# A quantised feed-forward: rounding, bounding and the bf16 write in two VectorE passes in place of three

## The chip, the cores and the metric

The program runs on one core of a Trainium2 chip. The metric is device time in microseconds (us) of one execution, taken as the median of several.

## The reference

A decoder of four layers works on `x` of 2 x 512 rows by 128. Each layer adds a self-attention, a cross-attention and a feed-forward of a different kind to `x`, each behind a layer norm. The change touches the third layer's feed-forward alone, in which rows and weights are brought to a few levels and multiplied as such:

```python
def _weight_quant(w):
    scale = 1.0 / jnp.clip(jnp.mean(jnp.abs(w)), 1e-05)
    wq = jnp.clip(jnp.round(w * scale), -1.0, 1.0) / scale
    return w + jax.lax.stop_gradient(wq - w)

def _act_quant(x):
    scale = 127.0 / jnp.clip(jnp.max(jnp.abs(x), axis=-1, keepdims=True), 1e-05)
    xq = jnp.clip(jnp.round(x * scale), -128.0, 127.0) / scale
    return x + jax.lax.stop_gradient(xq - x)

def _bitlinear(x, w):
    return jnp.einsum('bsi,oi->bso', _act_quant(x), _weight_quant(w))
gate = jax.nn.silu(_bitlinear(x, w_gate))
up = _bitlinear(x, w_up)
return _bitlinear(gate * up, w_down)
```

Here `x` is 1024 rows of 128, `gate` and `up` are 512 wide. The weights' levels (`core.wq`, bf16) and their means are made in an earlier stage.

## The kernel before

The twelve parts of the decoder are twelve stages, one after another, each a block in which all engines start together behind a barrier and that ends when all of them are done. Within a stage every engine runs its own instructions in the order in which the program writes them, and engines wait for one another on semaphores. Nothing is scheduled by a planner.

The stage in question is `quantised_feed_forward`. The 1024 rows are 8 tiles of 128 rows (`TILES`), 4 to each half of the batch (`TPB`). In its own order:

- `norm_vector` and `norm_gpsimd` make the normed rows `x_normed`; the 6 calls of `keep_busy` on TensorE have nothing to do with the result.
- `scales` (L1885 on) takes the largest absolute value of each row (L1886) and from it the factors 127/max (`scale`) and max/127 (`unit`).
- `quantise` (L1892 to L1899) brings values to whole numbers from -128 to 127 in bf16. It is called once for each half of the batch on 4 tiles of 128 values (`x_round` to `xq`), and once for each pair of tiles on 2 tiles of 512 values (`h` to `hq`). Adding the constant `MAGIC` (1.5 x 2^23) in f32 rounds to a whole number, and subtracting it gives that number back.
- TensorE transposes the 8 tiles of `xq` (L1939), ScalarE copies each half from PSUM (`xqT`, L1964), and TensorE multiplies tile after tile with the gate and the up weights (L1947).
- For each tile ScalarE takes the silu of the gate (L1969), and VectorE multiplies it with the up values (L1992) into `h`. After each second tile VectorE runs `scales` and `quantise` on the pair.
- `down` on TensorE transposes `hq` of a tile (L1911), waits for ScalarE's copy (L1921), and multiplies with the down weights (L1915); `output` on VectorE (L1925, L1927) adds the result to `x`. `earlier_pair(t)` puts down, copy and output of tiles 0 and 1 behind tile 3, of 2 and 3 behind tile 5, of 4 and 5 behind tile 7; 6 and 7 come at the end.

On VectorE a result that the next instruction reads is handed on through a semaphore, the `Chain`: `link(...)` issues an instruction that raises `dve_chain` at its end, and makes the engine wait for that before it goes on; `link.begin` issues without the wait. The first pass of `quantise` is issued with `begin` and waited for once (`link.finish`). The semaphore `ready` is what TensorE waits for.

Of the kernel before, what the change touches and what calls it, by code (L numbers as in the profile page):

```python
# [15 lines left out]
ALU = mybir.AluOpType  # L16
# [18 lines left out]
MAGIC = 12582912.0  # L35
# [1818 lines left out]
def quantised_feed_forward(core):  # L1854
# [10 lines left out]
    with ExitStack() as ctx:  # L1865
# [25 lines left out]

        def quantise(dve, link, scale, src, rounded_at, dst, ready):  # L1892

            tiles = src.shape[1]
            for t in range(tiles):
                link.begin(dve.tensor_scalar(rounded_at[:, t], src[:, t], scale[:, t:t + 1], MAGIC, ALU.mult, ALU.add))
            link.finish()
            link(dve.tensor_scalar(rounded_at, rounded_at, -MAGIC, 127.0, ALU.add, ALU.min))
            dve.tensor_scalar(dst, rounded_at, -128.0, None, ALU.max).then_inc(ready.handle, tiles)  # L1899

        def earlier_pair(t):

# [27 lines left out]
        with nc.Block() as block:  # L1930
# [45 lines left out]
            @block.vector  # L1976
            def _(dve):
                link = Chain(dve, chain)
                norm_vector(core, dve)
                xn_done = core.sig("ln_xn")  # L1980
                dve.wait_ge(xn_done.handle, xn_done.at(TILES))
                scales(dve, link, x_top[:, :], x_scale[:, :], x_unit[:, :], core.xn[:, :, :])
                for b in range(BATCH):
                    tiles = slice(b * TPB, (b + 1) * TPB)
                    quantise(dve, link, x_scale[:, tiles], core.xn[:, tiles, :], x_round[:, tiles, :],
                             xq[:, tiles, :], xq_ready)
                dve.tensor_scalar(x_gate[:, :], x_unit[:, :], means[:, 0:1], None, ALU.mult)\
                   .then_inc(x_gate_ready.handle, 1)
                link(dve.tensor_scalar(x_up[:, :], x_unit[:, :], means[:, 1:2], None, ALU.mult))
                for t in range(TILES):  # L1990
                    dve.wait_ge(gate_ready.handle, gate_ready.at(t + 1))
                    dve.scalar_tensor_tensor(h[:, t, :], core.bank[3 + 2 * (t % 2)], x_up[:, t:t + 1],  # L1992
                                             gate[:, t, :], ALU.mult, ALU.mult).then_inc(gu_read.handle, 1)
                    if t % 2 == 1:
                        pair = slice(t - 1, t + 1)
                        dve.wait_ge(gu_read.handle, gu_read.at(t + 1))
                        scales(dve, link, h_top[:, pair], h_scale[:, pair], h_unit[:, pair], h[:, pair, :])
                        quantise(dve, link, h_scale[:, pair], h[:, pair, :], h[:, pair, :], hq[:, pair, :], hq_ready)
                        for before in earlier_pair(t):
                            output(dve, link, before)  # L2000
                for t in (TILES - 2, TILES - 1):
                    output(dve, link, t)
                count[0] = link.count
# [835 lines left out]
```

## Time and profile before

| what | value |
|---|---|
| median of 3 runs | 1008.86 us (1004.7 to 1009.34) |
| the profiled execution | 1009.46 us |
| its span, from first to last instruction | 1007.7 us |
| its mean granted TensorE clock | 0.861 of full speed |
| the stage in question, by the timeline | from about 668.5 to 712.5 us of the span |

The span is 1.76 us shorter than the execution's own time: that is what lies around the instructions. Times in the profile count from the span's start. PE is TensorE's matmul, PEld its weight load, DVE VectorE, ACT ScalarE, POOL GpSimd. In a timeline an instruction's start is followed by its duration, and in brackets at the end by how long the engine had sat idle before it and whose work ended the wait.

### The profile page before, as it was taken

How to read it: one execution, taken by the hardware profiler on the slowest of the kernel's cores; microseconds unless marked ns; L12 is line 12 of the kernel's file. 1: busy time of each engine (PE TensorE's matmuls, PEld its weight loads, DVE VectorE, ACT ScalarE, POOL GpSimd, SP SyncE). 2: the span in 40 equal slices, each digit the busy share in tenths (PEclk: the TensorE clock that was granted, in tenths of full speed). 3: DMA queues.
4: the chain of work that ended last, by engine and by line, in shares of the span. 5: the costliest groups of instructions: out<-in, count | busy, mean ns of one | idle time of the engine just before them, and what ended most of it. 6: DMA issues, size and time to landing. Idle time of an engine off the chain costs nothing. (4 is left out here: it accounts for less than half of the span.)

```text
span 1007.7 us, 14790 instructions
## 1 busy us (share of the span) xinstructions
PE 769.3 (76%) x5228; PEld 463.0 (46%) x5228; DVE 578.3 (57%) x1424; ACT 444.8 (44%) x671; POOL 368.0 (37%) x742
## 2 busy tenths in 40 slices
PE   4799777799568878999988888765779977457760
PEld 2545364644332245667762222352444544347660
DVE  6978336510584167211158988378688837637772
ACT  3277613231147733322232877524237743137751
POOL 5467336200355531000042232120347633278572
PEclk9699978899788998999995999975769999757885
DMA  8330000000014001111001300000014000437632
GB/s 292 108 98 31 2 1 0 1 1 0 1 32 127 32 1 43 32 43 42 10 17 48 108 19 1 1 1 1 17 48 121 7 2 0 137 81 153 186 100 78
DMA packets 33630, 50.83 MB, mean 50 GB/s; under 512 B 4181, under 2 KB 22869, under 8 KB 33305
## 3 DMA queue, kind: packets, MB, share of 16 engines
q1 hardware_dynamic: 31576, 45.87, 14.8%
q0 software_dynamic: 1984, 4.07, 2.1%
q8 instruction: 39, 0.64, 0.3%
q14 instruction: 31, 0.25, 0.1%
HBM read 37.41 MB, written 12.52 MB: 50 GB/s over the span
## 5 line engine op out<-in xcount | busy, mean ns | idle before, releaser
L744 ACT ACTIVATE l_attn_probs<-psum 128x1024 f32<-128x1024 f32 (+3 forms) x256 | 189.9, 789 | 66.7 <-PE psum L685 66.0
L845 DVE TENSOR_REDUCE l_attn_maxes<-psum 128x1 f32<-128x512 f32 (+2 forms) x320 | 183.4, 630 | 36.6 <-PE psum L665 22.6
L702 PE MATMUL psum<-l_attn_probs,l_attn_v_now 128*32 128x512 f32 (+3 forms) x1024 | 110.4, 504 | 12.1 <-POOL l_attn_probs L566 9.0
L661 PE MATMUL psum<-heads_kT,heads_qT 64*128 64x512 bf16 (+3 forms) x384 | 103.5, 357 | 20.3 <-DVE l_attn_maxes L845 14.6
L138 POOL TENSOR_TENSOR rstd<-var_eps,minus_half 128x4 f32<-128x4 f32 x24 | 24.7, 1027 | 248.6 <-DVE var_eps L124 248.6
L566 POOL TENSOR_SCALAR_AFFINE_SELECT l_attn_probs<-l_attn_probs 128x256 f32<-128x256 f32 x192 | 79.9, 424 | 80.6 <-ACT l_attn_probs L744 78.3
L145 PE MATMUL psum<-constants 128*128 128x256 f32 x184 | 60.6, 496 | 32.5 <-PEq L1560 11.6
L685 PE MATMUL psum<-l_attn_q2T,heads_kT 64*128 64x512 bf16 (+3 forms) x384 | 68.8, 345 | 8.5 <-ACT l_attn_q2T L798 4.2
L163 ACT COPY x_normed_T<-psum 128x512 f32<-128x512 f32 x24 | 13.7, 587 | 117.8 <-PE psum L153 117.7
L145 PEld LDWEIGHTS psum<-constants 128*128 128x128 f32 x184 | 45.6, 257 | 43.3 <-issue 34.4
L1757 ACT ACTIVATE l_ffn_hT<-psum 128x1024 f32<-128x1024 f32 x32 | 32.7, 1023 | 67.8 <-PE psum L1735 67.8
L1765 DVE SCALAR_TENSOR_TENSOR l_ffn_acc<-psum,l_ffn_gates,l_ffn_acc 128x128 f32<-128x128 f32 x64 | 18.0, 344 | 77.3 <-PE psum L1748 77.3
L1735 PE MATMUL psum<-x_normed_T,l_ffn_w 128*128 128x512 f32 x128 | 59.0, 617 | 0.9 <-DVE l_ffn_probs L1821 0.9
L1748 PEld LDWEIGHTS psum<-l_ffn_w,l_ffn_hT 128*128 128x128 f32 x512 | 58.2, 192 | 2.9 <-issue 2.9
L1748 PE MATMUL psum<-l_ffn_w,l_ffn_hT 128*128 128x128 f32 x512 | 58.4, 275 | 0.0
L685 PEld LDWEIGHTS psum<-l_attn_q2T,heads_kT 64*128 64x128 bf16 x384 | 19.3, 94 | 77.0 <-ACT l_attn_probs L744 39.8
L661 PEld LDWEIGHTS psum<-heads_kT,heads_qT 64*128 64x128 bf16 x384 | 31.4, 97 | 48.8 <-DVE l_attn_maxes L845 39.7
L665 PEld LDWEIGHTS psum<-ident_halves_bf,mask_halves_bf 64*128 64x128 bf16 x512 | 39.6, 101 | 18.0 <-issue 5.0
L665 PE MATMUL psum<-ident_halves_bf,mask_halves_bf 64*128 64x64 bf16 x512 | 46.2, 199 | 0.0
L2174 PE MATMUL psum<-l_ffn_xT,l_ffn_w_up 128*128 128x128 f32 x248 | 41.0, 334 | 6.3 <-DMA l_ffn_w_up<-in_l_up 4.3
L2158 POOL DMA_INDIRECT l_ffn_answers<-l_ffn_block_x,l_ffn_target_at x31 | 38.4, 1237 | 19.9 <-DVE l_ffn_block_x L2295 12.0
L2174 PEld LDWEIGHTS psum<-l_ffn_xT,l_ffn_w_up 128*128 128x128 f32 x248 | 38.8, 246 | 8.3 <-issue 4.7
(341 smaller groups left out, 1462.9 us busy)
## 6 DMA issues: line engine op xcount, KB each, us to landing
l_ffn_w_up<-in_l_up SPq DMA_DIRECT2D x31, 256.0 KB
l_attn_stacks<-l_attn_split SPq DMA_DIRECT2D x24, 192.0 KB, 2.9
heads_qT<-l_attn_stacks SPq DMA_DIRECT2D x24, 192.0 KB
heads_kT<-l_attn_stacks SPq DMA_DIRECT2D x24, 192.0 KB
l_ffn_w<-in_l_w SPq DMA_DIRECT2D x16, 256.0 KB, 3.0
l_ffn_w_down<-in_l_down SPq DMA_DIRECT2D x31, 129.0 KB, 2.9
l_attn_stacks<-l_attn_split SPq DMA_DIRECT2D x24, 128.0 KB, 2.6
constants<-in_consts SPq DMA_DIRECT2D x1, 1686.0 KB, 6.7
```

What stands on the lines that cost most here:

```text
L145: pe.matmul(core.bank[7][:, 0:BANK // 2], core.ident, core.const["mask_halves"], start=True, stop=True)
L566: pool.affine_select(at, at, [[0, 2], [1, P]], ALU.is_ge, 0.0, base=0, channel_multiplier=-1)\
L661: last = pe.matmul(out, heads_of(qT, g, h // 2, half)[:, qt * P:(qt + 1) * P], heads_of(kT, g, h // 2, half)[:, 0:width], start=True, stop ...
L665: last = pe.matmul(out[:, at:at + STACK], core.mask_halves[rows_of(half), part, :], core.ident_halves[rows_of(half), :], start=False, stop ...
L685: last = pe.matmul(core.bank[2 + 2 * (u % 2) + half][:, 0:SEQ - q_from], heads_of(kT, g, pair, half)[:, kt * P:(kt + 1) * P], queries[:, q ...
L702: last = pe.matmul(core.bank[6][32 * h:32 * h + 32, q_from:SEQ], v_now[g % 2][:, kt, h, :], probs[(g * TPB + kt) % 3][:, h, q_from:SEQ], s ...
L744: act.activation(probs[(g * TPB + kt) % 3][:, 2 * pair:2 * pair + 2, q_from:SEQ], core.psum[:, b0:b0 + 2, 0:SEQ - q_from], ACT.Square if S ...
L845: dve.tensor_reduce(maxes[g % 2][:, qt, heads[0]:heads[-1] + 1:2], ring_bank(item)[:, 0:len(heads) * width].rearrange("p (h w) -> p h w", ...
L1735: last = pe.matmul(core.bank[2 + 2 * (c % 2) + b], w1[p][:, c * P:(c + 1) * P], core.xnT[:, b * SEQ:(b + 1) * SEQ], start=True, stop=True)
L1748: last = pe.matmul(core.bank[6 + b][:, t * P:(t + 1) * P], hT[p][:, c, at:at + P], w2[p][:, c * D:(c + 1) * D], start=c == 0, stop=c == C - 1)
L2158: pool.indirect_dma_start(answers, bass.IndirectOffsetOnAxis(ap=target_at[:, j:j + 1], axis=0), block_x[:, j, :], None).then_inc(spread_ou ...
L2174: last = pe.matmul(products(bank)[:, chunk(i, c)], w_up[:, up_at(s) + i, at:at + P], xT[s % 2][:, i * P:(i + 1) * P], start=True, stop=True)
```

## The change

In `quantise` the second pass, which subtracted `MAGIC` and bounded from above, wrote f32 in place and was waited for; a third pass bounded from below and wrote bf16. Now the second pass writes bf16 to `dst` and raises `ready`, and the bound from below is gone: the factor is 127 over the row's largest absolute value, so a scaled value does not go below -127. The first pass and `scales` are as they were.

```diff
 def quantise(dve, link, scale, src, rounded_at, dst, ready):
     tiles = src.shape[1]
     for t in range(tiles):
         link.begin(dve.tensor_scalar(rounded_at[:, t], src[:, t], scale[:, t:t + 1], MAGIC, ALU.mult, ALU.add))
     link.finish()
-    link(dve.tensor_scalar(rounded_at, rounded_at, -MAGIC, 127.0, ALU.add, ALU.min))
-    dve.tensor_scalar(dst, rounded_at, -128.0, None, ALU.max).then_inc(ready.handle, tiles)
+    dve.tensor_scalar(dst, rounded_at, -MAGIC, 127.0, ALU.add, ALU.min).then_inc(ready.handle, tiles)
```

On VectorE, this is where the two halves of the rows are brought to levels, as a difference between before and the change (the lines of the changed file are one or two further on). Each row is a group of like instructions in issue order.

```order
-L1896 TENSOR_SCALAR l_ffn_x_round<-x_normed,l_ffn_x_scale 128x128 x4
-L1898 TENSOR_SCALAR l_ffn_x_round<-l_ffn_x_round 128x512
-L1899 TENSOR_SCALAR l_ffn_xq<-l_ffn_x_round 128x512
-L1896 TENSOR_SCALAR l_ffn_x_round<-x_normed,l_ffn_x_scale 128x128 x4
-L1898 TENSOR_SCALAR l_ffn_x_round<-l_ffn_x_round 128x512
-L1899 TENSOR_SCALAR l_ffn_xq<-l_ffn_x_round 128x512
+L1898 TENSOR_SCALAR l_ffn_x_round<-x_normed,l_ffn_x_scale 128x128 x4
+L1900 TENSOR_SCALAR l_ffn_xq<-l_ffn_x_round 128x512
+L1898 TENSOR_SCALAR l_ffn_x_round<-x_normed,l_ffn_x_scale 128x128 x4
+L1900 TENSOR_SCALAR l_ffn_xq<-l_ffn_x_round 128x512
```

One instruction of 512 values is gone from each of the two calls, and nothing has changed places. In the four calls on pairs of tiles one instruction of 1024 values is gone from each, here from the first, which is followed by the next pair's products:

```order
-L1896 TENSOR_SCALAR l_ffn_h<-l_ffn_h,l_ffn_h_scale 128x512 x2
-L1898 TENSOR_SCALAR l_ffn_h<-l_ffn_h 128x1024
-L1899 TENSOR_SCALAR l_ffn_hq<-l_ffn_h 128x1024
-L1992 SCALAR_TENSOR_TENSOR l_ffn_h<-psum,l_ffn_x_up,l_ffn_gate 128x512 x2
+L1898 TENSOR_SCALAR l_ffn_h<-l_ffn_h,l_ffn_h_scale 128x512 x2
+L1900 TENSOR_SCALAR l_ffn_hq<-l_ffn_h 128x1024
+L1993 SCALAR_TENSOR_TENSOR l_ffn_h<-psum,l_ffn_x_up,l_ffn_gate 128x512 x2
```

Six instructions and six waits on `dve_chain` fewer in all; the other engines issue what they issued before, in the same order.

## Rows read from the trace of the kernel before

**Rows 1.** The page: span, and busy time and share of each engine

```profile
span 1007.7 us, 14790 instructions
PE 769.3 (76%) x5228; PEld 463.0 (46%) x5228; DVE 578.3 (57%) x1424; ACT 444.8 (44%) x671; POOL 368.0 (37%) x742
```

**Rows 2.** Windows: bounds, length; busy PE, PEld, DVE, ACT, POOL; clock, DMA share, GB/s

```profile
668.50:682.60 14.10, 8.13 (x32) 5.45 (x32) 10.11 (x45) 4.26 (x7) 2.05 (x2) 0.74 0.00 1
682.60:712.50 29.90, 14.23 (x76) 7.28 (x76) 25.38 (x60) 9.34 (x15) 0.00 (x0) 0.50 0.00 1
```

**Rows 3.** Timeline of VectorE, the two halves of the rows

```profile
676.51 0.43 DVE L1898 TENSOR_SCALAR l_ffn_x_round<-l_ffn_x_round 128x512 f32<-128x512 f32 x1
677.06 0.43 DVE L1899 TENSOR_SCALAR l_ffn_xq<-l_ffn_x_round 128x512 bf16<-128x512 f32 x1
677.40 0.87 DVE L1896 TENSOR_SCALAR l_ffn_x_round<-x_normed,l_ffn_x_scale 128x128 f32<-128x128 f32 x4
...
678.30 0.43 DVE L1898 TENSOR_SCALAR l_ffn_x_round<-l_ffn_x_round 128x512 f32<-128x512 f32 x1
678.84 0.43 DVE L1899 TENSOR_SCALAR l_ffn_xq<-l_ffn_x_round 128x512 bf16<-128x512 f32 x1
```

**Rows 4.** Timeline of all engines behind the second half's levels

```profile
679.33 0.40 PE L1939 MATMUL psum<-ident_bf,l_ffn_xq 128*128 128x128 bf16 x4 [1.39 <-DVE l_ffn_xq L1899]
...
679.56 1.78 PE L1947 MATMUL psum<-l_ffn_wq,l_ffn_xqT 128*128 128x512 bf16 x4
...
680.57 1.28 ACT L1969 ACT_TABLE_LOAD   x1 [0.23 <-PE psum L1947]
...
682.66 1.41 DVE L1992 SCALAR_TENSOR_TENSOR l_ffn_h<-psum,l_ffn_x_up,l_ffn_gate 128x512 f32<-128x512 f32 x2 [3.12 <-ACT l_ffn_gate L1969]
```

**Rows 5.** Timeline of VectorE, the first two of the four pairs

```profile
686.95 0.69 DVE L1898 TENSOR_SCALAR l_ffn_h<-l_ffn_h 128x1024 f32<-128x1024 f32 x1
687.75 0.69 DVE L1899 TENSOR_SCALAR l_ffn_hq<-l_ffn_h 128x1024 bf16<-128x1024 f32 x1
688.36 1.40 DVE L1992 SCALAR_TENSOR_TENSOR l_ffn_h<-psum,l_ffn_x_up,l_ffn_gate 128x512 f32<-128x512 f32 x2
...
692.64 0.69 DVE L1898 TENSOR_SCALAR l_ffn_h<-l_ffn_h 128x1024 f32<-128x1024 f32 x1
693.45 0.69 DVE L1899 TENSOR_SCALAR l_ffn_hq<-l_ffn_h 128x1024 bf16<-128x1024 f32 x1
...
695.07 1.40 DVE L1992 SCALAR_TENSOR_TENSOR l_ffn_h<-psum,l_ffn_x_up,l_ffn_gate 128x512 f32<-128x512 f32 x2
```

**Rows 6.** Timeline of TensorE and ScalarE, first pair's levels to the third pair's gates

```profile
688.50 0.61 PE L1911 MATMUL psum<-ident_bf,l_ffn_hq 128*128 128x128 bf16 x4 [3.08 <-DVE l_ffn_hq L1899]
...
691.90 1.92 PE L1947 MATMUL psum<-l_ffn_wq,l_ffn_xqT 128*128 128x512 bf16 x4
...
693.86 0.69 ACT L1969 ACTIVATE l_ffn_gate<-psum,l_ffn_x_gate 128x512 f32<-128x512 f32 x1 [0.17 <-PE psum L1947]
```

**Rows 7.** Timeline: the stage's end and the next stage's start

```profile
708.21 0.59 PE L1911 MATMUL psum<-ident_bf,l_ffn_hq 128*128 128x128 bf16 x4 [3.13 <-DVE x_resid L1927]
...
711.90 0.35 DVE L1927 SCALAR_TENSOR_TENSOR x_resid<-psum,l_ffn_h_unit,x_resid 128x128 f32<-128x128 f32 x1 [1.24 <-PE psum L1915]
712.57 0.87 DVE L119 BATCH_NORM_STATS2 bn_stats<-x_resid 128x6 f32<-128x128 f32 x4 [0.32 <-PEq L1930]
```

**Rows 8.** Groups by line and form, VectorE: count, busy us, mean ns, idle before

```profile
L1886 DVE TENSOR_REDUCE l_ffn_h_top<-l_ffn_h 128x2 f32<-128x1024 f32 x4 | 4.9, 1220 | 0.1
L1899 DVE TENSOR_SCALAR l_ffn_hq<-l_ffn_h 128x1024 bf16<-128x1024 f32 x4 | 2.8, 695 | 0.4
L1898 DVE TENSOR_SCALAR l_ffn_h<-l_ffn_h 128x1024 f32<-128x1024 f32 x4 | 2.8, 694 | 0.1
```

**Rows 9.** Windows in the next stage, columns as in rows 2

```profile
717.30:727.40 10.10, 7.86 (x33) 4.69 (x31) 5.18 (x13) 5.98 (x19) 2.74 (x10) 1.00 0.00 2
738.00:754.50 16.50, 12.98 (x105) 7.32 (x103) 13.73 (x22) 4.80 (x6) 4.56 (x14) 0.50 0.14 49
```

## The prediction

> **What bounds the kernel now.** I began with the page. Over the whole span TensorE is busiest with 76%, VectorE has 57% [rows 1]. Those are averages over twelve stages behind barriers, so they don't say what six VectorE instructions are worth; that is read in their own stage. The windows show it: up to the first product of gate and up, VectorE is busy 10.1 of 14.1 us, and from there to the stage's end 25.4 of 29.9 us, while TensorE has 14.2 us and ScalarE 9.3 us [rows 2]. The reader is to see an engine that is nearly full beside two that are half empty.
>
> A busy engine need not be the path, so I went on to the timeline, with one question: who waits for the levels that `quantise` writes? In the part on rows, TensorE's second four transposes wait for the second `xq` (idle 1.39 us, ended by L1899), its gate and up products follow at 679.56, ScalarE, which has waited for them, loads a table at 680.57 for 1.28 us and goes on to the silus, and VectorE, idle for 3.12 us, takes up the first silu at 682.66 [rows 4]. That is one chain without a gap of its own: what comes earlier at `xq` comes earlier at L1992. In the part on pairs, VectorE runs from 682.66 to the start of its last waits without a bracket: L1992 of the next pair starts at 688.36, before L1899 has ended at 687.75 + 0.69 = 688.44 [rows 5]. At the end TensorE's transposes wait 3.13 us for VectorE [rows 7], and two trips through down and output follow. VectorE's own order sets the stage's length, except for the trip through TensorE and ScalarE in the middle and the tail.
>
> **What is removed, step by step.** In each call the instruction L1898 goes, with the wait behind it. L1899 becomes an instruction with two arithmetic steps in place of one.
>
> *Rows, two calls.* What one removed pass costs on the path is the time from its start to the start of the next, since what stood behind it moves up to its place: 677.06 - 676.51 = 0.55 us and 678.84 - 678.30 = 0.54 us [rows 3]. Of that 0.43 us is duration and about 0.12 us the wait's hand-over. Both calls stand on the chain, as the second `xq` can't start before the first is done. Together 1.09 us.
>
> *Pairs, four calls.* 687.75 - 686.95 = 0.80 us, and 693.45 - 692.64 = 0.81 us [rows 5]; the other two calls in the timeline read 0.80 and 0.81 too. Together 3.22 us.
>
> *The new second pass.* The trace has no instruction with two steps from f32 to bf16. Its nearest rows enclose it: two steps, f32 to f32, 694 ns; one step, f32 to bf16, 695 ns [rows 8]. Neither the number of steps nor the type of the output changes anything at this size, so I take 695 ns and no added cost. At 512 values both read 0.43 us [rows 3]. The bound below: it can't be much cheaper, as neither half-way form is. The bound above: an instruction that goes through its 1024 values as slowly as the row maximum does, 1220 ns [rows 8]; that is the rival of the half rate below.
>
> *What might eat it.* No transfer and no GpSimd work lies in the pairs' stretch (GpSimd 0.00 us, DMA share 0.00 [rows 2]), so none can come to stand in the way. What can is the trip that brings the gates of the next pair. The third pair's gates come from this chain: levels of the first pair at 688.44, transposes at 688.50, copies and down products, gate and up products at 691.90, the second silu from 693.86 to 694.55 [rows 6]. VectorE takes up that pair at 695.07 and its second tile half of 1.40 us later, about 695.75 [rows 5]. With the change that silu comes 0.80 us earlier (it hangs on the first pair's levels), VectorE 1.60 us earlier (two calls): needed at 694.15, there at 693.75. So 0.4 us of cover is left, and the saving does not turn into a wait. The same reckoning in the timeline leaves more for the second pair, whose gates hang on no levels of `h`, and twice as much for the fourth. All of the 3.22 us go through to the last transposes, and the tail behind them (708.21 to 712.25) moves as a whole [rows 7]. The next stage starts 0.32 us behind the last engine's branch, as before.
>
> *The sum.* 1.09 + 3.22 = 4.31 us. Against the profiled execution's own time of 1009.46 us (span 1007.7 us) that is 1005.15 us. The median of the runs shown lies 0.6 us lower, at 1008.86 us, and the same sum against it gives 1004.55 us. That is 0.43% of the time. About 0.5%, some 5 us, is what a measurement of this kernel can tell from no change, so a true gain of this size most likely reads as "within 0.5%".
>
> *A rule that gives another sum.* The rows say that a pass that is waited for costs more than its successor's start without a wait: L1898 to L1899 takes 0.80 us, L1899 to L1992 only 688.36 - 687.75 = 0.61 us, and for 512 values 0.55 against 677.40 - 677.06 = 0.34 us [rows 3, 5]. If the wait were free, a removed pass would be worth only 0.61 and 0.34 us, and the sum 4 x 0.61 + 2 x 0.34 = 3.12 us. The Trainium skill, VectorE: DVE Perf Modes, section The DRAIN you can't avoid, has measured eight copies with and without a semaphore after each and found the same total: by it a semaphore between two VectorE instructions costs nothing extra. By that rule the time would be 1008.86 - 3.12 = 1005.7 us. Here the trace disagrees with it by about 0.2 us for each wait, and I go with the trace.
>
> **The rivals.**
>
> *The new pass runs at half the rate.* Then a pair's call saves 0.80 - (1.220 - 0.694) = 0.27 us, and a call on rows about 0.545 - 0.26 = 0.28 us: 1.1 + 0.6 = 1.7 us, 1007.2 us. Against it speak both neighbours of the form [rows 8]; for it only that the form itself is in no row. It would have to be slower still, above 1.5 us for 1024 values, to cost more than it replaces. Chance 0.07.
>
> *The wait is worth less than its row.* The gap of 0.1 us behind L1898 may in part belong to the read of what was just written, and the new second pass is also handed something just written. Then the saving is nearer 3.1 us, 1005.7 us. Against it: that first hand-over, L1896 to L1898, stays as it was. Chance 0.07.
>
> *TensorE's clock falls otherwise in the stages behind, to the bad side.* This is the rival on the other side. All of the pairs' stretch runs at a granted clock of 0.50, that is 1.2 GHz; at 717.3 to 727.4 it is 1.00, 2.4 GHz, and at 738 to 754.5 it is 0.50 again, although TensorE has work in 13.0 of 16.5 us there [rows 2, 9]. When the clock falls and rises is not fixed to a place of the program. If the shift of all later work by 4.3 us brings one more such stretch, its price is at most half of the 13.0 us, 6.5 us: 1004.55 + 6.5 = 1011.0 us, slower than before. It decides from 4.3 us of lost clock on, about two thirds of one such stretch. For it: the three runs of one and the same program lie 4.6 us apart. Against it: three of the four times known, with the profiled one, lie within 0.6 us. Chance 0.09. The Trainium skill, TensorE: Matmul & The Clock Gate, Part 1, says that the number of slow matmuls at a start differs from run to run of one kernel.
>
> *The same to the good side.* At 679.56 TensorE's first gate and up products take 1.78 us for four, 0.445 us each, nearly the 1.92 us of four at the low clock [rows 4, 6], while this part's mean clock is 0.74 [rows 2]; coming 1.09 us earlier, the two for tile 0 may still find the high clock and save up to half of their 0.89 us. And the run at 1004.7 us shows that the program can be 4 us below its median. With such luck 1000.5 us. Chance 0.11.
>
> **How the numbers follow.** The forecast, a saving of 4.3 us give or take 2, has the chance that is left, 0.66; predicted time 1004.5 us. The range reaches up to 1008.0, which takes in the half rate (1007.2) and the free wait (1005.7), and down to 1000.5, where the good luck lies; the bad luck and a remainder at both ends stay outside. Faster by over 0.5% means below 1003.8 us: three in ten of the forecast's cases (0.20) and the good luck (0.11), 0.31. Slower by over 0.5% (above 1013.9 us) needs one and a half of the bad stretches: 0.02. Within 0.5%: 0.67.
>
> **What would show each step.** In the profile of the changed kernel the new second pass should read 0.43 us for 512 values and 0.69 us for 1024; 1.22 us would be the half rate. The stretch from the first product on VectorE to the next stage's first statistics (682.66 to 712.57, 29.91 us [rows 4, 7]) should take 26.7 us, and the second `xq` should stand 1.09 us nearer to the stage's start. L1992 should carry a wait of about 3.1 us at the first pair and none at the other three; a wait for ScalarE there would mean that the 0.4 us of cover were not enough. A stretch of 26.7 us in an execution that is not 4 us shorter would mean that the difference lies elsewhere, and the granted clock of the later windows has to be looked at first. A stretch above 28 us would make the prediction wrong in its own terms.

## The result

| | before | the change |
|---|---|---|
| median | 1008.12 us (12 runs) | 1003.44 us (12 runs) |
| ratio, 95% interval | 1 | 0.9961 (0.9942 to 0.998) |
| the profiled execution | 1009.46 us | 1001.42 us |
| its span | 1007.7 us | 998.9 us |

The ratio is 3.9 us of 1008.12, with 2.0 to 5.8 us as its bounds; predicted were 4.31 us. It is clear of zero and within 0.5%. One run of the change, at 1163.52 us with its clock at 0.619, is left out of the ratio but stands in the median, and the two medians lie 4.7 us apart. The interval holds 3.12 and 3.84 us as well as 4.31, so the whole time can't say which price of a pass is right.

The two profiled executions differ by 8.0 us, twice as much, and their spans by 8.8 us. The change touches one stage, so that stage is compared by itself. Its length is the distance between the first statistics (L119) of the stage and those of the next. It was 43.81 us (668.76 to 712.57) and is 40.27 us (664.64 to 704.91): 3.54 us less. The other 5.3 us of the spans lie in stages whose code is the same, 4.12 us before this stage begins and 1.1 us behind it. Where the 4.12 us come from is seen in windows over two such stages, from the start of the second stage to that of the fourth. Before the change (columns as in [rows 2]):

```profile
145.94:189.21 43.27, 31.02 (x154) 21.36 (x155) 26.63 (x73) 12.56 (x22) 21.04 (x19) 0.91 0.00 1
189.21:265.30 76.09, 61.26 (x220) 34.09 (x221) 21.03 (x68) 12.81 (x21) 3.68 (x3) 0.86 0.00 0
```

With the change:

```profile
146.35:187.51 41.16, 28.32 (x154) 19.02 (x155) 26.61 (x73) 12.56 (x22) 21.06 (x19) 1.00 0.00 1
187.51:261.20 73.69, 59.01 (x220) 31.29 (x221) 21.02 (x68) 13.07 (x21) 3.68 (x3) 0.93 0.00 0
```

The same instructions on every engine, VectorE busy for the same time, and TensorE with a higher granted clock: 2.1 and 2.4 us shorter, and the second ends 4.1 us earlier. Who puts one profile beside another and credits the edit with the difference would be wrong by more than the edit itself.

Now the stage with the change. First its two parts, where [rows 2] stood at 14.10 and 29.90 us:

```profile
664.50:677.90 13.40, 8.96 (x31) 6.16 (x32) 9.28 (x43) 4.29 (x7) 2.05 (x2) 0.63 0.00 1
677.90:704.80 26.90, 14.22 (x76) 7.28 (x76) 22.59 (x56) 9.31 (x15) 0.00 (x0) 0.50 0.00 1
```

TensorE and ScalarE are as busy in the second part as before, VectorE has 2.8 us less, and the part is 3.0 us shorter: the reader sees that VectorE's time was the part's time.

The timeline of VectorE in the part on rows, which answers to [rows 3]:

```profile
671.49 0.88 DVE L1898 TENSOR_SCALAR l_ffn_x_round<-x_normed,l_ffn_x_scale 128x128 f32<-128x128 f32 x4
672.48 0.43 DVE L1900 TENSOR_SCALAR l_ffn_xq<-l_ffn_x_round 128x512 bf16<-128x512 f32 x1
672.83 0.87 DVE L1898 TENSOR_SCALAR l_ffn_x_round<-x_normed,l_ffn_x_scale 128x128 f32<-128x128 f32 x4
673.81 0.43 DVE L1900 TENSOR_SCALAR l_ffn_xq<-l_ffn_x_round 128x512 bf16<-128x512 f32 x1
```

and in the first two pairs, which answers to [rows 5], with the products that open the stretch and the statistics that end it:

```profile
677.93 1.41 DVE L1993 SCALAR_TENSOR_TENSOR l_ffn_h<-psum,l_ffn_x_up,l_ffn_gate 128x512 f32<-128x512 f32 x2 [3.42 <-ACT l_ffn_gate L1970]
...
681.30 0.88 DVE L1898 TENSOR_SCALAR l_ffn_h<-l_ffn_h,l_ffn_h_scale 128x512 f32<-128x512 f32 x2
682.29 0.69 DVE L1900 TENSOR_SCALAR l_ffn_hq<-l_ffn_h 128x1024 bf16<-128x1024 f32 x1
682.89 1.41 DVE L1993 SCALAR_TENSOR_TENSOR l_ffn_h<-psum,l_ffn_x_up,l_ffn_gate 128x512 f32<-128x512 f32 x2
...
688.88 1.40 DVE L1993 SCALAR_TENSOR_TENSOR l_ffn_h<-psum,l_ffn_x_up,l_ffn_gate 128x512 f32<-128x512 f32 x2
...
704.91 0.87 DVE L119 BATCH_NORM_STATS2 bn_stats<-x_resid 128x6 f32<-128x128 f32 x4 [0.32 <-PEq L1931]
```

Three readings. The fused pass takes 0.69 us for 1024 values and 0.43 us for 512: the full rate of its neighbours [rows 8]. No wait stands ahead of the later pairs' products. And the gap ahead of the fused pass is 682.29 - (681.30 + 0.88) = 0.11 us. Before, VectorE's first passes at this place were

```profile
686.03 0.88 DVE L1896 TENSOR_SCALAR l_ffn_h<-l_ffn_h,l_ffn_h_scale 128x512 f32<-128x512 f32 x2
```

so the gap ahead of L1898 was 686.95 - 686.91 = 0.04 us, and the 0.11 us stood ahead of L1899 [rows 5]. The wide gap did not go with the removed pass. It stayed with the one that writes the levels.

In sum, by stretches, in us:

| stretch | before | change | less | predicted |
|---|---|---|---|---|
| first rounding pass to the second `xq`, starts | 3.23 | 2.32 | 0.91 | 1.09 |
| second `xq` to the first product on VectorE | 3.82 | 4.12 | -0.30 | 0 |
| that product to the next stage | 29.91 | 26.98 | 2.93 | 3.22 |

The three add up to the 3.54 us of the stage. The middle one is the clock's, as the last experiment shows; without it the edit is worth 0.91 + 2.93 = 3.84 us.

### The profile page after: what moved, and what is told of

It is laid out like the page before. It is cut to its first block and busy times, and to the rows that moved or that the text cites. A ratio compares the mean times of both kernels' runs of the same rounds, so it can differ in the third digit from the quotient of the medians.

```text
span 998.9 us, 14783 instructions
## 1 busy us (share of the span) xinstructions
PE 766.0 (77%) x5227; PEld 458.9 (46%) x5228; DVE 573.9 (57%) x1418; ACT 445.2 (45%) x671; POOL 367.3 (37%) x742
## 5 line engine op out<-in xcount | busy, mean ns | idle before, releaser
L661 PE MATMUL psum<-heads_kT,heads_qT 64*128 64x512 bf16 (+3 forms) x384 | 104.2, 359 | 19.7 <-DVE l_attn_maxes L845 13.9
L163 ACT COPY x_normed_T<-psum 128x512 f32<-128x512 f32 x24 | 13.9, 587 | 115.4 <-PE psum L153 115.4
L1757 ACT ACTIVATE l_ffn_hT<-psum 128x1024 f32<-128x1024 f32 x32 | 32.8, 1024 | 66.8 <-PE psum L1735 66.8
```

The lines of the kernel that those rows point to most:

```text
L661: last = pe.matmul(out, heads_of(qT, g, h // 2, half)[:, qt * P:(qt + 1) * P], heads_of(kT, g, h // 2, half)[:, 0:width], start=True, stop ...
```

## The experiments

Theory A: a removed pass is worth its duration and 0.03 us of hand-over, 0.73 and 0.46 us, since the wide gap of 0.11 us belongs to the instruction behind it, which raises the semaphore `ready` by 2 or by 4, and such a raise costs about 0.08 us ahead of the instruction. Rival B: the gap comes from the bf16 output or from a destination other than the source. Rival C: part of the saving was lost because the trip through TensorE and ScalarE became the bound. The second stretch of the table is a question by itself. All stretches are read from VectorE's timelines.

### Rows alone, and pairs alone

```diff
-            dve.tensor_scalar(dst, rounded_at, -MAGIC, 127.0, ALU.add, ALU.min).then_inc(ready.handle, tiles)
+            if ready is xq_ready:       # in the other kernel: hq_ready
+                dve.tensor_scalar(dst, rounded_at, -MAGIC, 127.0, ALU.add, ALU.min).then_inc(ready.handle, tiles)
+            else:
+                link(dve.tensor_scalar(rounded_at, rounded_at, -MAGIC, 127.0, ALU.add, ALU.min))
+                dve.tensor_scalar(dst, rounded_at, -128.0, None, ALU.max).then_inc(ready.handle, tiles)
```

> The change is made for the two calls on rows alone; the four calls on pairs keep three passes. If the removed pass is worth what it is in the profile of the change, the time from the first rounding pass to the second xq is 2.32 us in place of 3.23 us (0.91 us less), and the stretch from the first product on VectorE to the next stage's statistics stays at 29.9 us. By the prediction's own terms it would be 1.09 us less. Whole time about 0.9 us under before, which no run of this kernel can tell.

> The change is made for the four calls on pairs alone. The stretch from the first product on VectorE to the next stage's statistics should be 27.0 us (4 x 0.73 us less than 29.9), as in the profile of the change; by the prediction's own terms 26.7 us. If the trip through TensorE and ScalarE had become the bound, VectorE would show a wait for ScalarE ahead of the products of the third pair. Whole time about 2.9 us under before.

Rows alone: 2.31 us to the second `xq`, 29.91 us for the pairs' stretch; ratio 0.999 (0.9968 to 1.0013), no difference to be told. Pairs alone: 3.23 us and 26.99 us; ratio 0.9962 (0.9942 to 0.9982). The two parts add up, each has the size that it has in the full change, and neither needs the other. For rival C, VectorE's timeline of pairs alone shows its products without a wait from the second pair on:

```profile
681.60 1.41 DVE L1997 SCALAR_TENSOR_TENSOR l_ffn_h<-psum,l_ffn_x_up,l_ffn_gate 128x512 f32<-128x512 f32 x2 [3.43 <-ACT l_ffn_gate L1974]
686.56 1.40 DVE L1997 SCALAR_TENSOR_TENSOR l_ffn_h<-psum,l_ffn_x_up,l_ffn_gate 128x512 f32<-128x512 f32 x2
692.54 1.40 DVE L1997 SCALAR_TENSOR_TENSOR l_ffn_h<-psum,l_ffn_x_up,l_ffn_gate 128x512 f32<-128x512 f32 x2
```

### `ready` raised by one for each call

```diff
-            dve.tensor_scalar(dst, rounded_at, -MAGIC, 127.0, ALU.add, ALU.min).then_inc(ready.handle, tiles)
+            dve.tensor_scalar(dst, rounded_at, -MAGIC, 127.0, ALU.add, ALU.min).then_inc(ready.handle, 1)
-                    pe.wait_ge(xq_ready.handle, xq_ready.at(t + 1))
+                    pe.wait_ge(xq_ready.handle, xq_ready.at(t // TPB + 1))
-            pe.wait_ge(hq_ready.handle, hq_ready.at(t + 1))
+            pe.wait_ge(hq_ready.handle, hq_ready.at(t // 2 + 1))
```

> The change, and the last pass of quantise raises the semaphore ready by 1 for each call where it raised it by 4 or by 2 (TensorE waits for the count of calls, not of tiles). Theory A: the gap of 0.11 us ahead of the pass that writes bf16, where all other hand-overs on VectorE have 0.03 us, belongs to an instruction that raises a semaphore by more than one. Then the gap falls to 0.03 us and the stretch of the pairs from 27.0 to 26.7 us, six calls together 0.5 us. Theory B: it belongs to the bf16 output or to a destination other than the source in these tiles; then the gap stays at 0.11 us.

VectorE's timeline, the first pair:

```profile
684.33 0.88 DVE L1898 TENSOR_SCALAR l_ffn_h<-l_ffn_h,l_ffn_h_scale 128x512 f32<-128x512 f32 x2
685.24 0.69 DVE L1900 TENSOR_SCALAR l_ffn_hq<-l_ffn_h 128x1024 bf16<-128x1024 f32 x1
685.85 1.40 DVE L1993 SCALAR_TENSOR_TENSOR l_ffn_h<-psum,l_ffn_x_up,l_ffn_gate 128x512 f32<-128x512 f32 x2
```

The gap is 685.24 - 685.21 = 0.03 us, the output and the destination being what they were. The stretch fell to 26.70 us and the part on rows to 2.16 us. Theory A foresaw this, rival B did not. Ratio to the kernel before 0.9951 (0.9931 to 0.997). TensorE's clock is no rival here, although in this profile it rose to 2.4 GHz for some 7 us of the pairs' stretch: the first two distances from one pair's products to the next fell from 4.96 to 4.89 us and from 5.99 to 5.91 us at 1.2 GHz, ahead of that rise, and the piece from the last levels to the next stage takes 5.71 us in both.

### Every hand-over raised by two

```diff
+class ChainByTwo(Chain):
+    def begin(self, instruction):
+        instruction.then_inc(self.paced.handle, 2)
+        self.count += 2
...
-                link = Chain(dve, chain)
+                link = ChainByTwo(dve, chain)
```

> The change, and in this stage each hand-over on VectorE's own semaphore raises it by 2 and waits for twice the count; nothing else differs. Theory A: each instruction that raises it by 2 gets a gap ahead of it of 0.11 us in place of 0.03, so each pair's three small instructions that are waited for, its first passes and its unit factor add 0.4 to 0.6 us a call, and the stretch of the pairs is 2 us longer or more, 29 us or above. Theory B: the gaps stay at 0.03 us and the stretch at 27.0 us.

The stretch grew to 28.41 us, 1.43 us over the change, less than the 2 us that were expected. The timeline of VectorE shows why, and where the gap lies:

```profile
683.02 1.22 DVE L1894 TENSOR_REDUCE l_ffn_h_top<-l_ffn_h 128x2 f32<-128x1024 f32 x1
684.34 0.17 DVE L1895 TENSOR_SCALAR l_ffn_h_top<-l_ffn_h_top 128x2 f32<-128x2 f32 x1
684.62 0.17 DVE L1896 RECIPROCAL l_ffn_h_scale<-l_ffn_h_top 128x2 f32<-128x2 f32 x1
684.70 0.15 DVE L1897 TENSOR_SCALAR l_ffn_h_unit<-l_ffn_h_top 128x2 f32<-128x2 f32 x1
684.95 0.17 DVE L1898 TENSOR_SCALAR l_ffn_h_scale<-l_ffn_h_scale 128x2 f32<-128x2 f32 x1
...
692.14 0.21 DVE L1934 TENSOR_SCALAR l_ffn_h_unit<-l_ffn_h_unit,l_ffn_means 128x1 f32<-128x1 f32 x1
692.39 0.35 DVE L1936 SCALAR_TENSOR_TENSOR x_resid<-psum,l_ffn_h_unit,x_resid 128x128 f32<-128x128 f32 x1
```

Ahead of L1895, L1896 and L1898, which wait and raise by two, the gap is 0.10 to 0.11 us. L1897 raises by two too, but waits for nothing: it starts 0.09 us before its predecessor's end, as ever. L1936 waits for a semaphore that was raised by two, but raises one by one: 692.39 - 692.35 = 0.04 us. So the cost lies ahead of the instruction that raises by more than one, and only where that instruction is held by a wait. There are five such in a call, L1894, L1895, L1896, L1898 and the first of L1906, each with 0.07 to 0.08 us more than before: about 5 x 0.075 us x 4 = 1.5 us against 1.43 measured. The expectation had counted those that don't wait as well. Why such a raise holds back an instruction that waits, no trace here shows.

### The second pass twice

```diff
+            link(dve.tensor_scalar(dst, rounded_at, -MAGIC, 127.0, ALU.add, ALU.min))
             dve.tensor_scalar(dst, rounded_at, -MAGIC, 127.0, ALU.add, ALU.min).then_inc(ready.handle, tiles)
```

> The change with the second pass issued twice: once raising VectorE's own semaphore by one and waited for, and once more as in the change. It puts back one pass for each call, now writing bf16. If a pass is worth its duration and a hand-over of 0.03 us, the stretch of the pairs goes from 27.0 to 29.9 us (4 x 0.73) and the part on rows from 2.32 to 3.24 us. By the prediction's terms (0.80 and 0.55 us) it would be 30.2 and 3.4 us.

29.89 us and 3.23 us, within 0.02 us of the kernel before. VectorE's timeline, first pair:

```profile
680.80 0.88 DVE L1898 TENSOR_SCALAR l_ffn_h<-l_ffn_h,l_ffn_h_scale 128x512 f32<-128x512 f32 x2
681.71 0.69 DVE L1900 TENSOR_SCALAR l_ffn_hq<-l_ffn_h 128x1024 bf16<-128x1024 f32 x1
682.51 0.69 DVE L1901 TENSOR_SCALAR l_ffn_hq<-l_ffn_h 128x1024 bf16<-128x1024 f32 x1
```

The first of two like instructions, raising by one, has 0.03 us ahead of it; the second, raising by two, 0.11 us. A pass put back costs 0.73 us on the path although the distance to the next start reads 0.80. Its execution took 1003.65 us, 4.5 us less than the median of the kernel before: a single execution says nothing at this size.

### The middle pass to a tile of its own

The kernel before, its middle pass writing f32 to a new tile `even`, from which the last pass reads:

```diff
-            link(dve.tensor_scalar(rounded_at, rounded_at, -MAGIC, 127.0, ALU.add, ALU.min))
-            dve.tensor_scalar(dst, rounded_at, -128.0, None, ALU.max).then_inc(ready.handle, tiles)
+            link(dve.tensor_scalar(even, rounded_at, -MAGIC, 127.0, ALU.add, ALU.min))
+            dve.tensor_scalar(dst, even, -128.0, None, ALU.max).then_inc(ready.handle, tiles)
```

> The kernel before with its three passes; the middle one writes f32 to a tile of its own in place of its source. If a destination other than the source made the gap ahead of an instruction, the gap ahead of the middle pass would grow from 0.03 to 0.11 us and the stretch of the pairs from 29.9 to 30.2 us. If the gap belongs to raising a semaphore by more than one, nothing changes: 29.9 us, 0.03 us ahead of the middle pass, 0.11 us ahead of the last.

29.88 us, and gaps of 0.03 to 0.04 and 0.11 us as before. The destination has no part in it.

### The two factors in two instructions

This version and the next stand on the one with `ready` raised by one.

```diff
-            link(dve.tensor_scalar(top, top, 1e-5, None, ALU.max))
-            link.begin(dve.reciprocal(scale, top))
-            link(dve.tensor_scalar(unit, top, 1.0 / 127.0, None, ALU.mult))
-            link(dve.tensor_scalar(scale, scale, 127.0, None, ALU.mult))
+            link(dve.tensor_scalar(unit, top, 1e-5, 1.0 / 127.0, ALU.max, ALU.mult))
+            link(dve.reciprocal(scale, unit))
```

> The change, ready raised by one, and the two factors of scales made in two small instructions in place of four: unit = max(top, 1e-5) / 127 in one, scale = 1 / unit in the next. From the timeline of the change each of the five calls is 0.25 us shorter. Stretch of the pairs 26.7 - 4 x 0.25 = 25.7 us, if VectorE is still what sets it: of the cover of 0.46 us that the third pair's second gate has in the profile of the change 0.33 us are used up, 0.13 us are left, so no wait for ScalarE is to be seen. Rival: the trip through TensorE and ScalarE is the bound now, then that wait appears and the stretch stays above 25.9 us. Whole time 5.3 us under before, of which 3.9 us are the change's.

25.62 us where 25.7 were expected, and no wait for ScalarE behind the first pair. Ratio 0.9942 (0.9919 to 0.9964).

### The output's factor once for each pair

```diff
                         quantise(dve, link, h_scale[:, pair], h[:, pair, :], h[:, pair, :], hq[:, pair, :], hq_ready)
+                        link.begin(dve.tensor_scalar(h_unit[:, pair], h_unit[:, pair], means[:, 2:3], None, ALU.mult))
...
-            link(dve.tensor_scalar(h_unit[:, t:t + 1], h_unit[:, t:t + 1], means[:, 2:3], None, ALU.mult))
+            link.finish()
```

> As short_scales, and the factor of the down product's output is made once for each pair behind its levels, in place of once for each tile ahead of its output. That takes two small instructions of 0.24 us away between the second pair's levels and the third pair's products and puts one there of about 0.15 us. By the reckoning of the cover it is now used up: VectorE should wait for ScalarE by about 0.2 us in the third pair, and the stretch fall to about 25.0 us, not by the full 4 x 0.33 us. If VectorE shows no wait there, the reckoning of the cover was wrong.

25.32 us, not 25.0. The timelines of ScalarE and VectorE at the third pair:

```profile
690.08 0.69 ACT L1968 ACTIVATE l_ffn_gate<-psum,l_ffn_x_gate 128x512 f32<-128x512 f32 x1 [0.17 <-PE psum L1946]
...
690.12 1.43 DVE L1991 SCALAR_TENSOR_TENSOR l_ffn_h<-psum,l_ffn_x_up,l_ffn_gate 128x512 f32<-128x512 f32 x2
```

The second silu ends at 690.77 us, and the two products take 1.43 us in place of 1.40: VectorE has caught up with ScalarE, and is held for 0.03 us, where 0.2 us were expected. The reckoning of the cover was right in kind and 0.15 us off in size. The whole saving is 0.30 us against the version ahead of it. From one pair's products to the next it is 5.64 - 5.41 and 5.63 - 5.43 us, some 0.2 us each, behind the second and third pairs; behind the first, where there was no output to serve, the instruction put in adds 4.75 - 4.62 = 0.13 us; and the piece from the last levels to the next stage stays at 5.72 us, since VectorE waits for TensorE there. Ratio to the kernel before 0.9933 (0.9907 to 0.9958): the lowest of those tried, with an interval that overlaps those of the change and of the two versions ahead of it. By the stage's length, 37.70 us against 40.27, it beats the change by 2.6 us, of which 0.5 us are the clock's (below) and 2.1 us its own; the whole time alone could not show that.

### The stretch between the rows and the first product

No kernel was made for this; the ten profiles show it. The stretch from the second `xq` to the first product on VectorE takes 3.62 or 3.63 us in four of them, 3.82 in one, and 4.06 to 4.13 in five, and VectorE's own work there is the same. It does not follow the edit: rows alone, whose rows are those of the change, has 3.62 us where the change has 4.12, and the middle pass to a tile of its own, with the three passes of before, has 4.13 where before has 3.82. With the change, all engines' timeline, which answers to [rows 4]:

```profile
674.29 0.61 PE L1940 MATMUL psum<-ident_bf,l_ffn_xq 128*128 128x128 bf16 x4 [0.93 <-DVE l_ffn_xq L1900]
...
675.12 1.49 PE L1948 MATMUL psum<-l_ffn_wq,l_ffn_xqT 128*128 128x512 bf16 x3 [0.22 <-issue]
...
675.84 1.28 ACT L1970 ACT_TABLE_LOAD   x1 [0.32 <-PE psum L1948]
```

With `ready` raised by one:

```profile
677.82 0.40 PE L1940 MATMUL psum<-ident_bf,l_ffn_xq 128*128 128x128 bf16 x4 [0.85 <-DVE l_ffn_xq L1900]
...
678.05 1.20 PE L1948 MATMUL psum<-l_ffn_wq,l_ffn_xqT 128*128 128x512 bf16 x4
...
678.86 1.28 ACT L1970 ACT_TABLE_LOAD   x1
```

Four transposes take 0.61 us in the one and 0.40 us in the other, and from their start to that of the table load it is 1.55 against 1.04 us. The windows tell which clock each had. The change:

```profile
673.50:674.00 0.50, 0.00 (x0) 0.00 (x0) 0.39 (x2) 0.48 (x1) 0.00 (x0) 0.65 0.00 0
674.00:677.00 3.00, 2.10 (x7) 0.86 (x8) 0.51 (x3) 1.75 (x2) 0.00 (x0) 0.50 0.00 0
```

`ready` raised by one:

```profile
677.00:678.00 1.00, 0.18 (x4) 0.18 (x4) 0.96 (x5) 0.58 (x1) 0.00 (x0) 1.00 0.00 0
678.00:679.00 1.00, 1.00 (x8) 0.35 (x5) 0.04 (x1) 0.73 (x2) 0.00 (x0) 0.89 0.00 0
```

In the profile of the change the clock went from 2.4 to 1.2 GHz ahead of the second transposes, in that of `ready` raised by one behind tile 0's products, and in the kernel before between the two. In these three TensorE had had little to do ahead of the fall: by the windows it was busy for 0.85 us of the last 3.0 in the change, 1.36 with `ready` raised by one, 0.76 before. Counted from the stage's start the fall came at 9.0 to 13.9 us over the ten profiles. So the 0.30 us follow where the clock fell, not the edit.

## Why the prediction was right, and where it missed

**The path.** Right. VectorE set the length of both parts that the edit touches, both calls on rows and all four on pairs counted in full, and the tail moved as a whole: each of the two experiments on one part alone gave its part of the saving.

**The cost of a removed pass.** The step that missed: "what one removed pass costs on the path is the time from its start to the start of the next". That gave 0.80 and 0.545 us; measured are 0.73 (2.93 / 4) and 0.46 us (0.91 / 2). The distance between two starts holds the gap ahead of the second instruction, and 0.08 us of that gap belonged to L1899, as it raised `ready` by 2 or 4. It stays when the pass in front goes. Six times 0.08 us is, to rounding, the difference of 0.47 us between 4.31 and 3.84 us. VectorE's timeline of the kernel before could have told so, in the stage that makes the weights' levels:

```profile
412.05 0.43 DVE L1715 TENSOR_SCALAR l_ffn_rounded<-l_ffn_rounded 128x512 f32<-128x512 f32 x1
412.51 0.43 DVE L1716 TENSOR_SCALAR l_ffn_wq<-l_ffn_rounded 128x512 bf16<-128x512 f32 x1
```

L1716 has the form of L1899, waits as it does, and raises by one; it starts 0.03 us behind its predecessor.

**The new pass.** Right: 694 ns and 427 ns on average, as its neighbours. The rival of the half rate falls.

**The wait that is free.** Falls as a price: the removed passes were worth 3.84 us, not 3.12. A wait cost 0.12 us on this path, 0.03 us of gap and 0.09 us of overlap that an instruction without a wait has; the prediction's "about 0.2 us for each wait" was too much by the same 0.08 us. The Trainium skill, VectorE: DVE Perf Modes, The DRAIN you can't avoid, has measured a semaphore after each of eight copies to cost nothing extra. Taken as a rule for other VectorE instructions, that does not hold in these traces.

**The wait that is worth less than its row.** This rival, given 0.07, named the step that missed: of the gap of 0.11 us only 0.03 went. Its reason was another, the read of what was just written, and falls: with `ready` raised by one the new pass reads the same fresh values behind 0.03 us. Its price of 3.1 us was too low.

**The cover.** Right in kind. The change leaves 0.46 us ahead of the third pair's second gate (688.39 + 0.69 against about 689.54 us), 0.4 had been reckoned; the versions with shorter factors used it up, and the wait then appeared.

**The sum and its surroundings.** 4.31 us predicted, 3.84 us from VectorE's stretches, 3.54 us for the stage in the profiled execution, 3.9 us (2.0 to 5.8) from the runs. That the runs' 3.9 us lie so near to 3.84 is in part luck, as the interval is 3.8 us wide. The first product's wait was to be 3.1 us and was 3.42, as the clock fell ahead of the second transposes. So the good-side clock rival's first reason, a high clock for tile 0's products, did not come in the profiled execution; rows alone, with 3.62 us, shows that it can. Its second reason, the spread of the program's own time, did: 5.3 us of the spans lie in other stages, 4.12 us of them ahead of the edit, and over the ten profiles this stage begins at 663.2 to 669.3 us, behind the same code in each. The forecast for the whole time, within 0.5%, held.

## What to carry to other kernels

A removed instruction was worth its duration and the gap ahead of itself here, not the distance to the next start: ask first which of the two neighbours the gap belongs to, and look for the same pair of forms elsewhere in the trace. An edit worth a few microseconds is to be judged by the length of its own stage between two barriers, whose stretches on VectorE repeated here within 0.03 us, and not by one execution beside another. Before taking more out of the busiest engine, reckon the cover of what comes back to it from the others; here 0.46 us were left, and the next two steps used them.

## What the runs showed of the hardware

- An instruction on VectorE that waits for its predecessor's end and raises a semaphore by 2 or 4 starts 0.10 to 0.12 us behind that end, one that raises by 1, 0.03 to 0.04 us. By 2 or by 4 makes no difference (0.11 us each in the change), and L1897, which raised by two without a wait, started no later than with one. Raising by more than one works here, at 0.08 us each. The Trainium skill, Trainium Kernel Development and Optimization, Key Constraints, has compute semaphores increment by 1.
- From f32 to f32 or to bf16, one or two arithmetic steps with constants: 0.43 us for 512 values, 0.69 us for 1024.
- The granted clock fell at 9.0 to 13.9 us into this stage from execution to execution of nearly the same program, and moved a stretch of 3.6 us by up to 0.5 us.
